# Two load queues in place of one, an earlier gate product and more warm-up matmuls in a graph network kernel

### What is the reference?

```python
h = relu(layernorm(x))
for l in range(5):
    m = einsum('bnd,de->bne', h, weight[l])
    agg = einsum('bij,bid->bjd', adj != 0, m)
    i_r, i_z, i_n = split(agg @ w_ih.T + b_ih, 3)
    h_r, h_z, h_n = split(h @ w_hh.T + b_hh, 3)
    r, z = sigmoid(i_r + h_r), sigmoid(i_z + h_z)
    h = (1 - z) * tanh(i_n + r * h_n) + z * h
x = x + h * mask
h = relu(layernorm(x))
x = x + adj_norm @ (h @ weight_out) + bias     # adj_norm = D^-1/2 adj D^-1/2
```

### Which lines change?

The three loads of layer weights leave SyncE's queue and are issued by ScalarE, ahead of its first activation, in the order `wr`, `wf`, `wm`. On TensorE the products of `h` of step 0 come before its aggregation in place of after `unite(1)`, and warm-ups go from 6 to 7 before `unite(0)`, with 4 more between it and the transposes and 2 more behind those.

```diff
             load(0)
-            sp.dma_start(wf[:], w_first).then_inc(in_first, 16)
             load(1)
-            sp.dma_start(wr[:], w_recur).then_inc(in_recur, 16)
             load_adj(0)
             load(2)
-            sp.dma_start(wm[:], w_rest).then_inc(in_rest, 16)
             load_adj(1)
             load(3)
             for c in range(2, B):
...
             pe.wait_ge(warm_ready, 1)
-            warm_up(6)
+            warm_up(7)
             unite(0)
+            warm_up(4)
             transposes(0)
+            warm_up(2)
+            hn_and_r(0)
             aggregate(0)
             unite(1)
             for s in range(FIRST):
-                hn_and_r(s)
+                if s:
+                    hn_and_r(s)
                 unite(s + 2)
                 transposes(s + 1)
                 r_rest(s)
...
         def _(act):
+            act.dma_start(wr[:], w_recur).then_inc(in_recur, 16)
+            act.dma_start(wf[:], w_first).then_inc(in_first, 16)
+            act.dma_start(wm[:], w_rest).then_inc(in_rest, 16)
             act.wait_ge(const_done, 3)
             nc.scalar.activation(spare_act[:], spare_act[:], ACT.Sigmoid)
```

### What did one profiled run look like?

The page is one execution under the profiler, slowest core; times in us unless marked ns, Lnnn a source line. Parts: engine busy times, 40 slices in busy tenths (PEclk is TensorE's granted clock), DMA queues, the critical chain, the costliest instruction groups (busy, mean ns, idle before and its releaser), DMA issues.

```text
span 85.0 us, 1802 instructions; the slowest of 8 cores (84.0 to 85.0 us)
## 1 busy us (share of the span) xinstructions
PE 75.3 (89%) x572; PEld 71.4 (84%) x572; DVE 67.3 (79%) x206; ACT 58.7 (69%) x165; POOL 57.3 (67%) x88
## 2 busy tenths in 40 slices
PE   5931599999999999999999999999999997598960
PEld 5900576989999999999999999999999996597860
DVE  0330993797899779988998899878988888999790
ACT  6005350999887878998889888976876868475800
POOL 3212557098983999499798976799566697899400
PEclk9998555999999999999999999999999999999999
DMA  1989997000000000000000000000000000000033
GB/s 31 199 205 280 298 338 287 33 0 8 0 0 4 0 0 4 8 0 0 4 0 0 0 8 0 0 0 0 0 0 8 4 0 0 0 0 0 4 116 131
DMA packets 2889, 4.18 MB, mean 49 GB/s; under 512 B 320, under 2 KB 1600, under 8 KB 2880
## 3 DMA queue, kind: packets, MB, share of 16 engines
q1 hardware_dynamic: 2880, 4.07, 16.5%
HBM read 3.55 MB, written 0.52 MB: 48 GB/s over the span
## 4 chain that ended last, share of the span: by engine, by line
PE 75%; DVE 11%; DMA 7%; SPq 2%; issue 1%; DVEq 0%
DMA adjs<-adj 7%; PE ps_p L243 6%; PE ps_p L250 6%; PE ps_r L195 6%; PE ps_r L198 6%; PE ps_r L194 6%; PE ps_z L195 5%; PE ps_z L194 5%; PE ps_z L198 5%; PE ps_t L230 5%; PE ps_hn L213 3%; PE ps_hn L194 3%; PE ps_hn L195 3%; PE ps_hn L198 3%; PE ps_in L198 3%; PE ps_in L194 3%
## 5 line engine op out<-in xcount | busy, mean ns | idle before, releaser
L900 POOL TENSOR_TENSOR h_lo<-h,h_hi 128x256 fp32r<-128x256 f32 x16 | 11.9, 741 | 9.4 <-ACT h_hi L475 9.2
L910 POOL TENSOR_TENSOR zh<-z_g,h 128x256 f32<-128x256 f32 x20 | 15.2, 761 | 1.3 <-ACT z_g L465 1.3
L459 ACT ACTIVATE r_g<-ps_r,b_rz 128x256 f32<-128x256 f32 x20 | 9.5, 475 | 3.3 <-PE ps_r L198 3.2
L453 ACT ACTIVATE p_hi<-ps_p 128x256 fp32r<-128x256 f32 x20 | 7.7, 385 | 4.2 <-PE ps_p L250 4.2
L243 PE MATMUL ps_p<-edge,n_hi 128*128 128x256 f32 x40 | 8.4, 293 | 2.3 <-DVE edge L620 2.3
L471 ACT ACTIVATE ps_in<-ps_in,wr 128x256 f32<-128x256 f32 x20 | 9.0, 451 | 1.9 <-DVE ps_in L649 1.5
L662 DVE TENSOR_TENSOR h<-zh,ps_in 128x256 f32<-128x256 f32 x20 | 8.4, 421 | 2.4 <-POOL zh L910 1.8
L641 DVE SCALAR_TENSOR_TENSOR rhn<-ps_hn,wr,r_g 128x256 f32<-128x256 f32 x20 | 9.6, 478 | 0.0
L465 ACT ACTIVATE z_g<-ps_z,b_rz 128x256 f32<-128x256 f32 x20 | 9.4, 472 | 0.0
L655 DVE SCALAR_TENSOR_TENSOR ps_in<-z_g,ps_in 128x256 f32<-128x256 f32 x20 | 8.5, 423 | 1.2 <-ACT ps_in L471 1.2
L230 PE MATMUL ps_t<-ident,h 128*128 128x128 f32 x40 | 7.9, 279 | 1.6 <-DVE h L602 1.6
(11 more groups left out here) (150 smaller groups left out, 280.7 us busy)
## 6 DMA issues: line engine op xcount, KB each, us to landing
adjs<-adj SPq DMA_DIRECT2D x4, 256.0 KB, 6.4
adjts<-adj_t SPq DMA_DIRECT2D x4, 256.0 KB, 7.3
xs<-x SPq DMA_DIRECT2D x4, 128.0 KB, 4.8
out<-y SPq DMA_DIRECT2D x4, 128.0 KB, 1.7
wf<-w_first SPq DMA_DIRECT2D x1, 256.0 KB, 2.7
wm<-w_rest SPq DMA_DIRECT2D x1, 256.0 KB, 5.9
wt<-w_tail SPq DMA_DIRECT2D x1, 196.0 KB, 6.6
wr<-w_recur SPq DMA_DIRECT2D x1, 195.0 KB, 5.3
```

The lines of the kernel that those rows point to most:

```text
L459: nc.scalar.activation(r_g[s % 2][:], ps_r[:, 0:N], ACT.Sigmoid, bias=b_rz[:, 0:1]).then_inc(r_done, 1)
L900: nc.gpsimd.tensor_tensor(h_lo[graph[s]][:], h[graph[s]][:], h_hi[graph[s]][:].bitcast(F32), ALU.subtract).then_inc(h_lo_done, 1)
L910: nc.gpsimd.tensor_tensor(zh[s % 2][:], z_g[s % 2][:], h[graph[s]][:], ALU.mult).then_inc(zh_done, 1)
```

### How long did it take before?

| what | value |
|---|---|
| device time, median of 3 runs | 87.16 us (87.09 to 87.31) |
| profiled execution: span of the slowest core, first to last instruction | 85.0 us (cores 84.0 to 85.0) |
| TensorE matmul (PE) busy | 75.3 us, 89% |
| VectorE (DVE) busy | 67.3 us, 79% |
| ScalarE (ACT) busy | 58.7 us, 69% |
| GpSimd (POOL) busy | 57.3 us, 67% |
| loads and stores over hardware queues | 4.07 MB |
| loads of `adj`, issue to landing, median | 6.4 us |
| chain that ended last: TensorE, VectorE, DMA | 75%, 11%, 7% |

### Faster or slower?

The kernel now needs 0.9% more time.

The kernel with the change took 88.38 us, the kernel before 87.67 us beside it (medians of 20 runs each). The ratio is 1.009, with a 95% interval of 1.0063 to 1.0116.

A forecast was written before the change was run, and what follows sets the result against it. It took TensorE's first step, bounded by a load and the clock, to set the end: 2.2 us back, less 0.7 for h_lo and about 0.3 vector work, 1.2 net, 86.0; late wf made it 86.1 us, range 84.8 to 87.8.

The forecast's parts named there:

- the early `wr`: ScalarE's weights wr, at 7.39 before, come about 2 us earlier, so GpSimd's v_lo no longer overlaps the edge mask.
- the shorter stretch: TensorE between 9.40 and 14.64: matmuls taking 5.2 us at half speed take about 3 if the clock holds, 2.2 back.
- less 0.7 for waiting on h_lo before the aggregation: Step 0 on TensorE: waiting for h_lo ahead of the aggregation takes 0.7 us off the 2.2 us gained.
- a term that was too small: Load of wf, sharing with the other queue: estimated to land at 5 to 6.5 us in place of 4.21.
- The losing way: wf after 6 us, TensorE idles, clock falls, six half-speed warm-ups precede transposes: about 1 us lost, 88.0; slower overall 0.29.
- The premise that a core's end is set by when its first step is through: From about 14 us TensorE is busy without a break, so the first step's finish sets a core's end.

### Why was the prediction wrong?

**Main cause.** The change puts work in front of step 0's aggregation on TensorE: a gate product that waits for `h_lo` (the remainder of the transposed `h`), and six warm-ups behind `unite(0)`, whose weights `wf` now land later. With the loads alone the kernel took 0.9947 of the time before (0.9902 to 0.9993). On top of these loads the moved gate product brought it to 1.0093, the warm-ups to 1.0053, and both together, which is the change, to 1.009. They don't add: from the start of the six gate matmuls to the aggregation it took 1.42 us on every core without the late warm-ups, with them 0.78 to 1.33, so that they give back in clock much of what they take in time. The aggregation started at 9.2 to 9.8 us before, 8.4 to 9.3 with the loads alone, and 11.0 to 13.4 with the change. On cores where `wf` came equally late (first used at 7.1 to 7.5 us), the last part of step 0's reset gate started at 13.61 us with the loads alone, 14.78 with the warm-ups added, 15.03 and 15.51 with the moved product added, and 15.03 to 15.27 with both.

**Point by point.**

- The forecast was 86.1 us in a range of 84.8 to 87.8, faster with a chance of 0.58. It took 88.38 us, against 87.67 us of the kernel before beside it. The forecast started from the 87.16 us of three earlier runs, so half a microsecond of the miss is the starting point; but it said 1.1 us less, and it came to 0.7 us more.
- Right: the early `wr`. It was said to come about 2 us earlier, and came 3 us earlier (its rounding starts at 4.37 us on the slowest core, 7.39 before); GpSimd's remainder of it no longer falls on the edge mask, which took 0.43 us in place of 1.04.
- Right in kind and near in size: the shorter stretch. From the first needed matmul to the last part of the reset gate it was to save about 2.2 us by running at full speed. It went from 5.00 us (9.40 to 14.40) to 3.23 us (12.04 to 15.27) on the slowest cores: 1.77 us, with the gate product at its head still at half speed.
- Wrong, and the step that failed: "less 0.7 for waiting on h_lo before the aggregation". That sum took the start of the stretch to slip from 9.40 to 10.1 us, with `h_lo` where it was. But `h_lo` hangs on the transposes, and these now stand behind `wf` and four warm-ups. The stretch starts at 12.04 us, 2.64 later: more than the 1.77 that it saves, and the difference, 0.87 us, is the later reset gate.
- Under it lies a term that was too small: `wf` was estimated to land at 5 to 6.5 us; on the eight cores its first use started at 5.6 to 7.5 us, on the slowest at 7.24. The estimate went by the bytes up to its end on its queue and a share for the other one. Which queue it stood on hardly mattered: with `wf` alone put back behind the first x on SyncE's queue, it was still first used at 6.5 to 7.3, and that kernel took 1.0061 of the time before.
- The losing way was named: late `wf`, a slow clock, and warm-ups at half speed in front of the transposes, 88.0 us. In the main this came about: the eight warm-up instructions took 1.7 us on the slowest core, and on six of eight cores `unite(0)` ran wholly at half speed (1.65 us against 0.91; before on four of eight). It was taken for the exception, because on most cores of the kernel before `wf` came by 5.4 us. But it leaves out the moved product: with the loads and that product, and none of these six warm-ups, the kernel was as slow (88.31 us). That 88.0 lies so near 88.38 is in part luck.
- Left out: the slowest of eight cores sets the time. With loads and warm-ups but the old order, the core with the earliest `wf` (5.84 us) started the last part of the reset gate at 11.93 us, and another (7.24) at 14.78. The average span of that kernel's cores was as long as before, and the kernel slower by 0.5%. A forecast for the likeliest core was too hopeful for the slowest.
- Left out as well: the clock can be lost again behind the warm-ups. In the change an early `wf` was no help. On core 4, which had it first of all (5.64 us), the warm-ups ran at full speed and were through at 8.25; TensorE then waited 2.00 us for `h_lo`, did the gate product and the aggregation at full speed, and then fell to half speed (granted clock 0.50 from 12 us on, and 256-column matmuls 0.21 us apart at 14.6 us). So its reset gate started at 14.22, amid the 13.6 to 14.5 of the kernel before (start, length, what; below them a window with its length, busy PE, PEld, DVE, ACT and POOL, granted clock, DMA share and GB/s):

```profile
10.25 0.36 PE L191 MATMUL ps_hn<-h_hi,v_hi 128*128 128x256 f32 x1 [2.00 <-DVE h_lo L630]
...
14.22 0.56 PE L191 MATMUL ps_r<-p_hi,u_hi 128*128 128x256 f32 x1
```

```profile
12.00:13.00 1.00, 1.00 (x3) 0.67 (x2) 0.71 (x4) 0.20 (x2) 0.20 (x1) 0.50 1.03 356
```

- The premise that a core's end is set by when its first step is through held before, and less well with the change. From the last part of step 0's reset gate to the end the cores took 70.4 to 70.6 us before and 70.5 to 71.7 with the change. In the profiled executions the mean core's span is 1.0 us longer: 0.46 us of it lie before that reset gate, 0.21 between it and the last result, and 0.33 behind the last result, where with added warm-ups the last stores took longer on most cores (below). On the slowest cores these parts are 0.87, 0.29 and 0.14 us. The longer end also comes with the old loads. What part of the 0.9% each is stays open, since the device time grew by 0.3 to 0.4 us less than the slowest span.

**What stays open.** Whether warm-ups and order together help with the old loads: the comparison says 0.9947 (0.9883 to 1.001), from three of ten runs, the mean of all ten 87.57 us against 87.48. The late warm-ups alone, with old loads and old order, weren't run. Why the device time exceeds the slowest span by less in the kernels with another order or more warm-ups isn't known.

### What carries over to other kernels?

On an engine that works in order, a filler matmul is free only while the instruction behind it can't start anyway; put behind a load whose landing varies by 2 us from core to core, it can be free on the cores that are early and stands in the way on the ones that set the time. If a long wait follows it, the clock that it has won can be lost again. Work moved forward must be ready when the work it overtakes is: here the overtaken aggregation needed only `h` rounded and the edge mask to start, the moved product needed the transposes and `h_lo`. Try the parts of such a change one by one: one of the three was a gain of about 0.5%, hidden in a loss of 0.9%.

### What did the runs show of the hardware?

- A second queue didn't add transfer rate. With three loads on ScalarE's queue the median x took 6.7 us to land in place of 4.8 and adj 8.4 in place of 6.4, on the slowest cores, though none was issued later than before; between 2 and 13 us the cores moved 249 to 274 GB/s, against 253 to 266 before. The Trainium skill, page "DMA: Bandwidth & Descriptors", section "Issuing engines are not separate DMA queues", says that transfers of all issuing engines run on the same 16 DMA engines and interleave, and that starting them on several saves only the time of issue; the trace agrees, with these numbers.
- The clock column read 1.00 where TensorE ran at half speed: on the slowest core of the change from 12 to 13 us, with 256-column matmuls 0.21 us apart against 0.12 later (these are the levels of 1.2 and 2.4 GHz). It also read 1.00 for the first warm-ups, whose instructions started 0.24 us apart, against 0.125 on a core where eight of them ran at full speed (1.00 us from 6.39 to 7.39). The Trainium skill, page "TensorE: Matmul & The Clock Gate", Part 1, says that "the default state is throttled, and activity releases the throttle"; the slow first warm-ups agree.
- With more warm-ups at the start came longer stores at the end. On SyncE the issue of a store took 0.33 to 0.35 us on every core of the kernel before, and up to 1.13 us on a core of the change:

```profile
L183 SPq DMA_DIRECT2D out<-y x4: 344/390/1128, 80.2 to 83.1; - x4
```

  (core 5 of the change: shortest, median and longest issue in ns, first and last start in us). On this core the DMA record between 81 and 82 us has one instruction packet among the stores, where the kernel before has none:

```profile
q8 instruction: 1, 0.02, 7.4%
```

  (queue, kind, packets, MB, share of 16 engines). Over the eight kernels, 23 of 64 cores show a fifth packet on that queue in place of four, all in kernels with added warm-ups, and 22 of the 23 have the long issue, none of the other 41. From the last result to the end these 23 took 2.66 us in the mean, the others 2.06 to 2.45. That the packet holds up the stores is inferred from their coming together; why it comes on some cores and not on others wasn't tried. The kernel with another order and no added warm-ups has no such packet.
